# A CIN tower in split fp32: odd and half tile from one product, the half tile's low part on GpSimd, two later places in the order

**Profiler page.** One profiled execution on the slowest core, in us unless ns is written; L12 is line 12 of the kernel. 1 busy time (PEld: TensorE's weight loads), 2 busy tenths in 40 slices (PEclk: granted clock), 3 DMA queues, 4 the chain that ended last, 5 costly groups with the idle time before them and its releaser, 6 DMA issues.

```text
span 1314.6 us, 15880 instructions
## 1 busy us (share of the span) xinstructions
PE 1211.5 (92%) x4412; PEld 787.2 (60%) x4412; DVE 1160.6 (88%) x1097; ACT 710.3 (54%) x877; POOL 980.6 (75%) x649
## 2 busy tenths in 40 slices
PE   0289899999999999999999999999999999999997
PEld 0246566666666655666666666666656666666665
DVE  3179899998999999999999999999999999999995
ACT  0145655556555565556555566555555665555553
POOL 7678778977888768886788778887689865664563
PEclk9999899999999999999999999999999999999998
DMA  6166655555665545566555556655456664555540
GB/s 168 43 232 207 230 189 199 181 172 185 230 231 190 191 150 191 198 230 229 173 195 172 179 202 230 229 168 198 153 185 219 231 230 165 197 176 180 196 160 1
DMA packets 116267, 245.97 MB, mean 187 GB/s; under 512 B 11314, under 2 KB 23587, under 8 KB 112260
## 3 DMA queue, kind: packets, MB, share of 16 engines
q1 hardware_dynamic: 99364, 238.40, 51.4%
q0 software_dynamic: 9984, 2.58, 2.5%
q10 hardware_dynamic: 6880, 4.53, 1.3%
HBM read 232.68 MB, written 12.78 MB: 187 GB/s over the span
## 4 chain that ended last, share of the span: by engine, by line
PE 33%; DVE 24%; issue 21%; ACT 11%; POOL 8%; DVEq 1%; DMA 1%; ACTq 1%; POOLq 0%
PE acc L824 11%; DVE zfull L703 10%; PE acc L818 10%; PE acc L835 8%; POOL emb L428 6%; ACT zhigh L556 5%; DVE zlow L715 5%; DVE zp L707 3%; ACT h L565 3%; DVE zlast L721 3%; DVE zp L700 3%; PE acc L806 2%; POOL zlow_pool L451 2%; ACT dir L565 1%; DVE ztile L698 1%
## 5 line engine op out<-in xcount | busy, mean ns | idle before, releaser
L451 POOL TENSOR_TENSOR zlow_pool<-zfull,zhigh 128x1024 fp32r<-128x1024 f32 x256 | 609.3, 2398 | 220.1 <-ACT zhigh L556 219.3
L824 PE MATMUL acc<-zhigh,whigh 128*128 128x512 f32 x896 | 391.3, 437 | 39.8 <-ACT zhigh L556 39.0
L428 POOL DMA_INDIRECT emb<-in_tbl,idx x312 | 296.4, 950 | 97.0 <-issue 87.2
L824 PE MATMUL acc<-zhigh,wlow 128*128 128x512 f32 x896 | 354.3, 395 | 0.0
L703 DVE TENSOR_TENSOR zfull<-xb,h 128x1024 f32<-128x1024 f32 x256 | 305.9, 1216 | 2.0
L556 ACT ACTIVATE zhigh<-zfull 128x1024 fp32r<-128x1024 f32 x256 | 270.9, 1058 | 62.1 <-DVE zfull L703 49.4
L556 ACT ACTIVATE zhigh<-zp 128x1024 fp32r<-128x1024 f32 x192 | 196.4, 1023 | 199.7 <-DVE zp L707 172.0
L715 DVE TENSOR_TENSOR zlow<-zp,zhigh 128x1024 fp32r<-128x1024 f32 x192 | 234.2, 1220 | 31.2 <-ACT zhigh L556 30.8
L824 PEld LDWEIGHTS acc<-zhigh,whigh 128*128 128x128 f32 x896 | 170.0, 190 | 131.2 <-ACT zhigh L556 91.0
L707 DVE TENSOR_TENSOR zp<-xb,h 128x1024 f32<-128x1024 f32 x192 | 235.9, 1229 | 12.0
L818 PE MATMUL acc<-z,w_sb 128*128 128x512 f32 x512 | 240.3, 592 | 0.0
(11 more groups left out here) (86 smaller groups left out, 757.9 us busy)
## 6 DMA issues: line engine op xcount, KB each, us to landing
xb<-x_dram SPq DMA_DIRECT2D x128, 1024.0 KB, 5.9
z<-x_dram SPq DMA_DIRECT2D x31, 1792.0 KB, 9.5
xb<-x_dram SPq DMA_DIRECT2D x32, 768.0 KB, 4.3
x_dram<-xdup SPq DMA_DIRECT2D x32, 390.0 KB
xb<-x_dram SPq DMA_DIRECT2D x64, 128.0 KB, 4.4
emb<-in_tbl,idx POOLq DMA_INDIRECT x312, 2.4
xb<-in_w ACTq DMA_DIRECT2D x14, 128.0 KB, 5.0
wt_sb<-in_wt ACTq DMA_DIRECT2D x2, 512.0 KB, 4.5
```

Of the source, the lines that this page charges most:

```text
L428: pool.indirect_dma_start(out=emb[:, f * D:(f + 1) * D], out_offset=None, in_=tables[f], in_offset=bass.IndirectOffsetOnAxis(ap=idx[:, f:f ...
L451: pool.tensor_tensor(zlow_pool[:, grp.low_slot, :, :], zfull[:, grp.pool_slot, :, :], zhigh[:, grp.slot, :, :].bitcast(FP32), ALU.subtract ...
L824: ins = pe.matmul(bank, part[:, k, i, :], zhigh[:, grp.slot, i, :], start=False, stop=False)
```

**Starting point.**

| | before |
|---|---|
| median of 3 runs | 1315.96 us (1314.57 to 1315.99) |
| profiled execution, its own time | 1316.41 us |
| span of the profile | 1314.6 us |
| granted TensorE clock | 0.99 of full speed |
| TensorE matmul busy | 1211.5 us (92%) |
| VectorE busy | 1160.6 us (88%) |
| GpSimd busy | 980.6 us (75%) |
| ScalarE busy | 710.3 us (54%) |
| chain that ended last | PE 33%, DVE 24%, issue 21%, ACT 11%, POOL 8% |
| of it, by line | DVE zp L700 3%, DVE zlast L721 3%, DVE ztile L698 1% |

**Reference program.**

```python
e = jnp.stack([tbl_0[ids[:, 0]], ..., tbl_38[ids[:, 38]]], axis=1)      # (1024, 39, 16)
def _cin(x, Ws, bs):                                                     # Ws: three of (39 * Fk, 128)
    h = x
    for i, (W, b) in enumerate(zip(Ws, bs)):
        Wr = W.reshape(F0, Fk, L)
        z = jnp.einsum('bfd,bgd->bfgd', x, h)
        cur = jax.nn.relu(jnp.einsum('bfgd,fgl->bld', z, Wr) + b[None, :, None])
        if i != n - 1:
            h = cur[:, :L // 2]
            direct = cur[:, L // 2:]
        else:
            direct = cur
        outs.append(direct)
    return jnp.concatenate(outs, axis=1).sum(-1)
h = jnp.concatenate([z, dense_ctx], axis=1)
h = jnp.maximum(h @ W_top1 + b_top1, 0.0)
h = jnp.maximum(h @ W_top2 + b_top2, 0.0)
y = h @ W_top3
```

**Modification.** Three things move. The whole odd tile and the half tile of place 0 are formed by one VectorE product of 128x1024 into a wider `ztile`, in SBUF, instead of two of 128x512, one into SBUF and one into PSUM (`zp`). The half tile's low part is formed by GpSimd ahead of its other low parts of the layer, on the lower 64 partitions, instead of by VectorE after place 1 on the upper 64; the halves of `wlast_low` change places with it. In the orders, TensorE takes the half tile after place 5 instead of 2, ScalarE evicts the last layer of the chunk before at place 7 instead of 4, and GpSimd adds it up after the fourth low part instead of the third. The buffer `half` is dropped (the folds are done in place) and makes room for the wider `ztile`.

```diff
-HALF_AT = 2
+HALF_AT = 5
-EVACUATE2_AT = 4
+EVACUATE2_AT = 7
-SUM2_AT = 2
+SUM2_AT = 3
-        ztile = sb("ztile", [128, N])
+        ztile = sb("ztile", [128, 2, N])
-        half = sb("half", [128, 2, N // 2])
...
@@ gpsimd
             def fold(bt, i, total, done):
                 pool.wait_ge(done, ADDS * (bt + 1))
-                pool.tensor_tensor(half[:, i, :], total[:, 0:N // 2], total[:, N // 2:N], ALU.add).then_inc(folded, 1)
+                pool.tensor_tensor(total[:, 0:N // 2], total[:, 0:N // 2], total[:, N // 2:N], ALU.add).then_inc(folded, 1)
...
+            def low_half(s, layer):
+                pool.wait_ge(half_high, 2 * s + layer + 1)
+                pool.tensor_tensor(zlast[0:H, :], ztile[0:H, 1, :], zlast[0:H, :].bitcast(FP32),
+                                   ALU.subtract).then_inc(half_low, 1)
...
                 for layer in range(2):
                     done = 0
+                    low_half(s, layer)
                     for o in range(XPAIRS):
@@ scalar
             def high_half(s, layer):
-                act.wait_ge(half_ready, 2 * s + layer + 1)
+                act.wait_ge(tile_ready, 2 * s + layer + 1)
                 wait_past(act, half_done, 2 * s + layer)
-                act.activation(zlast[:, :], zp[:, 0, :], ACT.Copy).then_inc(half_high, 1)
+                act.activation(zlast[:, :], ztile[:, 1, :], ACT.Copy).then_inc(half_high, 1)
@@ vector
                 if grp.kind == "T":
                     wait_past(dve, main_done, grp.tile_free)
-                    dve.tensor_tensor(ztile[:, :], xb[:, T1 - 2, :], h[:, :], ALU.mult).then_inc(tile_ready, 1)
-                    wait_past(dve, vector_low, len(places("V")) * s + sum(place[0] < grp.layer for place in places("V")))
-                    dve.tensor_tensor(zp[:, 0, :], xb[:, T1 - 1, :], h[:, :], ALU.mult).then_inc(half_ready, 1)
+                    wait_past(dve, half_low, 2 * s + grp.layer)
+                    dve.tensor_tensor(ztile[:, :, :], x, wide, ALU.mult).then_inc(tile_ready, 1)
...
                 elif grp.kind == "V":
                     wait_past(dve, vector_low, grp.vector_done - 1)
-                    dve.wait_ge(half_low, 2 * s + grp.layer + 1)
                     dve.tensor_tensor(zp[:, :, :], x, wide, ALU.mult).then_inc(full_ready, 1)
...
-            def low_half(s, layer):
-                dve.wait_ge(half_high, 2 * s + layer + 1)
-                dve.tensor_tensor(zlast[H:128, :], zp[H:128, 0, :], zlast[H:128, :].bitcast(FP32),
-                                  ALU.subtract).then_inc(half_low, 1)
...
                     product(h, s, grp)
-                    if o == 1:
-                        low_half(s, layer)
...
-            dve.tensor_tensor(wlast_low[0:H, :, :], wlast_sb[0:H, :, :], wlast_high[0:H, :, :].bitcast(FP32),
+            dve.tensor_tensor(wlast_low[H:128, :, :], wlast_sb[H:128, :, :], wlast_high[H:128, :, :].bitcast(FP32),
                               ALU.subtract).then_inc(w_split, 1)
...
+            dve.memset(wlast_low[0:H, :, :].bitcast(FP32), 0.0).then_inc(w_split, 1)
...
@@ tensor
-                    ins = pe.matmul(bank, wtile_sb[:, grp.layer, :], ztile[:, :], start=True, stop=False)
+                    ins = pe.matmul(bank, wtile_sb[:, grp.layer, :], ztile[:, 0, :], start=True, stop=False)
```

More of the change, by code:

```diff
@@ L194, in build @@
         tile_ready = sem("tile_ready")
-        half_ready = sem("half_ready")
         full_ready = sem("full_ready")
@@ L442, in fold @@
                 pool.wait_ge(done, ADDS * (bt + 1))
-                pool.tensor_tensor(half[:, i, :], total[:, 0:N // 2], total[:, N // 2:N], ALU.add).then_inc(folded, 1)
+                pool.tensor_tensor(total[:, 0:N // 2], total[:, 0:N // 2], total[:, N // 2:N], ALU.add).then_inc(folded, 1)
                 wait_past(pool, top_sum[0], bt)
                 pool.wait_ge(folded, 4 * bt + 2 * i + 1)
-                pool.tensor_tensor(feat[:, i, :], half[:, i, 0:BT], half[:, i, BT:2 * BT], ALU.add).then_inc(folded, 1)
+                pool.tensor_tensor(feat[:, i, :], total[:, 0:BT], total[:, BT:2 * BT], ALU.add).then_inc(folded, 1)
             def low_part(grp):
@@ L748, in _ @@
             dve.wait_ge(w_split, 1)
-            dve.tensor_tensor(wlast_low[0:H, :, :], wlast_sb[0:H, :, :], wlast_high[0:H, :, :].bitcast(FP32),
+            dve.tensor_tensor(wlast_low[H:128, :, :], wlast_sb[H:128, :, :], wlast_high[H:128, :, :].bitcast(FP32),
                               ALU.subtract).then_inc(w_split, 1)
-            dve.tensor_copy(wlast_low[H:128, :, :],
-                            dense_sb[H:128, 0:2 * L].rearrange("p (t l) -> p t l", l=L)).then_inc(w_split, 1)
+            dve.memset(wlast_low[0:H, :, :].bitcast(FP32), 0.0).then_inc(w_split, 1)
             for i in range(len(SPLIT)):
@@ L778, in _ @@
             dve.wait_ge(folded, 4 * (NBT - 1))
-            dve.tensor_tensor(half[:, 1, :], sum2[:, 0:N // 2], sum2[:, N // 2:N], ALU.add).then_inc(last_folded, 1)
+            dve.tensor_tensor(sum2[:, 0:N // 2], sum2[:, 0:N // 2], sum2[:, N // 2:N], ALU.add).then_inc(last_folded, 1)
             dve.wait_ge(last_folded, 2)
             dve.wait_ge(top_sum[0], NBT - 1)
-            dve.tensor_tensor(feat[:, 1, :], half[:, 1, 0:BT], half[:, 1, BT:2 * BT], ALU.add).then_inc(last_folded, 1)
+            dve.tensor_tensor(feat[:, 1, :], sum2[:, 0:BT], sum2[:, BT:2 * BT], ALU.add).then_inc(last_folded, 1)
         @block.tensor
```

**Predicted.** The prediction took VectorE to set the pace where the change acts. From 1316 us it took off 38 us of VectorE's saving and added 8 us given back by GpSimd: 1286 us, range 1268 to 1304 us.

**Outcome.** Run time went down by 1.1%.

| | before | after |
|---|---|---|
| median | 1315.26 us | 1301.06 us (1299.87 to 1302.7) |
| ratio, 95% interval | | 0.9893 (0.9876 to 0.991) |
| span of the profile | 1314.6 us | 1299.3 us |
| VectorE busy | 1160.6 us | 1100.3 us |
| GpSimd busy | 980.6 us | 1059.8 us |

The change makes the kernel 14.2 us faster, 1.1%. The forecast was 30 us. First the page of after: busy time by engine, and the chain that ended last.

The account below looks back on a forecast made before the run.

Parts of the forecast that it names:

- VectorE is 0.85 us shorter per layer, 54 us in all: On VectorE, per layer: 0.68, 0.69 and 0.69 us removed, one product of 1.21 us added; 64 x 0.85 = 54 us less.
- 70% of it, 38 us, lies on the path: Half-tile work is about 7% of the chain, 92 of its 132 us, so 38 us of VectorE's saving shorten the kernel.
- The later places count for nothing: On ScalarE, the later eviction takes 0.7 us out of its way at place 4; nothing was counted for it.
- Each half tile's low part costs GpSimd 1.30 us, 83 us in all: Moved to GpSimd: 64 subtractions of 512 elements, about 1.30 us each by the nearest row, 83 us.
- GpSimd gives back 8 us: GpSimd's low parts hold up ScalarE's ring of four in about a quarter of the layers, 0.5 us each, 8 us lost.
- GpSimd can take it, since it waits 219 us: GpSimd waits 219.3 us for high parts, so on average it can take the moved subtractions, even with 38 us less time.
- The place ahead of the low parts is what hurts: GpSimd does the moved work ahead of a layer's low parts, after 5 or 6 gathers of 1.23 us, where already late.
- The other side: GpSimd becomes pacemaker: in each of 64 layers its 1.30 us stand against 0.85 saved, 29 us slower, 1345 us; slower 0.09.

**Why the prediction was right in its mechanism and wrong in its size.**

The main cause of the measured outcome: VectorE's saving is on the path, and the whole change would be worth about 47 us, but GpSimd's queue takes some 32 of them back. With the gathers that GpSimd issues during the layers left out of both kernels, the change is worth 1309.05 - 1262.38 = 46.7 us instead of 14.2. The prediction had the same two terms, 38 us gained and 8 us given back. Both were too small, and the one given back by far the more, so that the two errors offset each other in part.

- *VectorE is 0.85 us shorter per layer, 54 us in all.* Right, and low: by the distances between the starts of its products it is 1.10 us, 70 us in all (0.97 us up to the third product of a layer, 3.23 to 2.26 us, and 0.13 us up to the next). Layer 2, where nothing else is in the way, got 1.1 us shorter (17.1 to 16.0, 16.5 to 15.4). Distances between starts hold what durations do not show. With the one product and the later places but the half tile's low part still on VectorE, the kernel took 1297.0 us, 28 us less than with the later places alone (1325.1 us), where durations give 64 x 0.16 = 10 us and the starts 64 x 0.49 = 31 us. Why the starts moved apart in the kernel before is open: a wait of VectorE for its own last instruction and the partitions and memory of the half tile's low part all changed at once.
- *70% of it, 38 us, lies on the path.* The share was about right: with GpSimd out of the way the whole change gave 46.7 us, two thirds of 70, the cost of the later places already taken off. TensorE's wait for high parts fell from 91.0 to 33.4 us.
- *The later places count for nothing.* Wrong. Alone they cost 8.8 us (1325.14 us): the two half-tile matmuls left a stretch where TensorE waited for one where it did not. What they are worth beside the faster VectorE was not measured by itself.
- *Each half tile's low part costs GpSimd 1.30 us, 83 us in all.* Right: 1.29 us, 82.4 us.
- *GpSimd gives back 8 us: its low parts hold up ScalarE in a quarter of the layers, by 0.5 us each.* ScalarE's fifth high part of a layer (the rounded product) goes into a buffer that GpSimd must first have read for its first low part (the product minus the high part). This is the step that failed: GpSimd gave back 46.7 - 14.2 = 32.5 us, some 4 to 5 of it in the first batch tile. The quarter was near, the 0.5 us was not. ScalarE waited for GpSimd's low parts in 20 of 64 layers, by 57.5 / 20 = 2.9 us each, part of which it would have waited for VectorE anyway. The loss per hit is 32.5 / 20 = 1.6 us on average, and most of it sits in one layer in eight: in batch tiles 2 to 7 the layer 1 of the first chunk took 144.8 us together, and 123.5 us with the gathers left out.
- *GpSimd can take it, since it waits 219 us.* That total is a sum over all layers, and it is spread unevenly. Per batch tile GpSimd has, by the trace of the kernel after, 32 low parts of 2.40, 8 of 1.29, 39 gathers of (296.0 + 89.0) / 312 = 1.23, 6 sums of 1.29 and two folds of 0.74 + 0.46 us: 145 us, where the kernel without its gathers needs 147.7 us for a tile. That is hardly any room. Gathers follow seven of the eight layers and not the layer 2 of the second chunk; GpSimd idles there and in the next two layers, 8.9 us in the fifth tile, and from then on it runs without waiting for another engine until the next tile's second chunk, with the stall in between. With one gather fewer in each group, 58 us of work, the kernel took 1275.6 us, 25 us less.
- *The place ahead of the low parts is what hurts.* Wrong: put after the first low part it took 1301.5 us, the same. What counts is all that GpSimd has to do between its last idle moment and the low part that the others need.
- The stall is larger than the 1.29 us of work that moved. In that layer of the fifth tile the first low part ends 11.1 us in, and TensorE has run out of other matmuls at 690.80, 8.4 us in. Before, it ended 8.9 us in, and TensorE came to it at 9.6. So of TensorE's 2.70 us of idle time 1.15 come from the faster pace of the others and 2.16 from the later GpSimd, less 0.63 us of slack that was there before. With the low part back on VectorE and all gathers in place this layer took 21.3 us, not 25.0.
- The clock is the smaller part of the loss. After the same 2.5 to 2.7 us of idle TensorE, the granted clock of the next 5 us was 0.66 in tiles 2, 5 and 7 and 1.00 in tiles 3, 4 and 6. By estimate a fall costs 5 x (1 - 0.66) = 1.7 us, and the layer took 25.0 us with it and 23.4 us without. Three falls in tiles 2 to 7 are 5 of the 21.3 us that this layer loses there; the rest is the wait.
- *The other side: GpSimd is the pacemaker and the kernel is slower.* The mechanism was the true one in part of the layers. It did not turn the sign, since only some layers meet it while all gain. But for the moved low part by itself it did: with that back on VectorE the kernel is faster, 0.9847 (0.9831 to 0.9864) against 0.9893 (0.9876 to 0.991).

Open: why VectorE's starts moved closer together, which of the later places costs what, and what the kernel would do with the gathers spread over all eight layers; none was tried.

**What to carry to other kernels.**

An engine's total of waiting is no budget: count its work between its last idle moment and the instruction that others need, and compare that with the pace that the change will bring, not with the pace before. When work moves from the pacemaker to an engine with bursts (here 5 or 6 gathers in a row), the second is late twice over: it finishes later, and it is needed earlier. And where a fixed piece of TensorE's work stands relative to its last wait decides whether it is free: here two matmuls ahead of the wait cost nothing, behind it all of their 0.46 us.

**What the runs showed of the hardware.**

- TensorE's clock: after 2.70 us without work in the kernel after, the granted clock was 0.66 on average over the next 5 us, a mix of its two levels (1.2 and 2.4 GHz), and matmuls of 512 columns started 0.43 us apart instead of 0.23. It was still 1.00 in the first 1.5 us after the idle time (693.50 to 695.00) and 0.52 in the 2 us behind them. Idle times of 2.51 to 2.70 us in six batch tiles were followed by such a fall in three and by a clock of 1.00 in the other three. Over the whole run the mean granted clock was 0.988, and 0.996 without the gathers. The Trainium skill, "TensorE: Matmul & The Clock Gate", section "Wait — 56ns, not 53.3ns?", gives 426.7 ns from start to start at 512 columns for the lower level; the 0.43 us of this trace agree.
- The same subtraction of 64x512 takes 0.69 us on VectorE and 1.29 us on GpSimd; the one of 128x1024 1.22 and 2.40 us. The Trainium skill, "GPSIMD Engine Reference", section "3.1 Elementwise — side-by-side cycle accounting", has a ratio of 1.96 for an fp32 addition; the traces show 1.87 and 1.97. GpSimd takes as long for 64 partitions of 512 as for 128 (1.29 us, its sums).
- VectorE's products of 128x1024 took 1213 ns on average in the kernel after, with GpSimd busy for 82% of the span, and 1216 ns in the kernel before without gathers, with GpSimd busy for 56%; GpSimd's low parts took 2400 and 2397 ns. No contention between the two is to be seen in these averages.
- Back to back products of 128x1024 on VectorE start 1.13 us apart, though each is recorded as 1.21 to 1.23 us. In the kernel before, the half tile's low part (on the upper 64 partitions, reading PSUM) and the two products after it started 0.03, 0.11 and 0.03 us after the end of the instruction ahead of them; with that low part on the lower 64 partitions and reading SBUF they started 0.06 to 0.08 us ahead of it. Which of the differences does it, the runs do not separate.
